# Out-degrees of a graph counted in the second edge pass instead of in the ranking stage; narrower slot one-hots in the permutation stage

**Profile.** How to read it: one execution, slowest core, us unless ns; L and a number is a source line. 1 busy time by engine, 2 the same in 40 slices (tenths; PEclk the granted TensorE clock), 3 DMA queues, 4 the chain that set the end, 5 groups by cost and what they waited for, 6 DMA issues and landing times. The chain is left out here.

```text
span 8095.7 us, 216702 instructions
## 1 busy us (share of the span) xinstructions
PE 6524.1 (81%) x58649; PEld 5543.9 (68%) x59048; DVE 6098.4 (75%) x20027; ACT 3205.9 (40%) x8786; POOL 4357.1 (54%) x5518
## 2 busy tenths in 40 slices
PE   5845687997788888888868978876988884997887
PEld 4845687655566666666667777765977774996775
DVE  7899666776777777777776777767877766887776
ACT  4833332333333333333235520005640005668995
POOL 0000455433777777777534567773667751667771
PEclk8965899999777777877789999998999996999996
DMA  0000676554344444444346877786877764887773
GB/s 25 2 2 1 174 199 182 147 149 130 103 107 106 106 107 106 107 106 106 93 158 246 287 236 208 208 186 216 338 283 208 208 179 136 339 338 208 208 208 117
DMA packets 675773, 1330.39 MB, mean 164 GB/s; under 512 B 123188, under 2 KB 181212, under 8 KB 675256
## 3 DMA queue, kind: packets, MB, share of 16 engines
q1 hardware_dynamic: 454279, 772.63, 28.8%
q0 software_dynamic: 199040, 544.46, 24.9%
q10 hardware_dynamic: 22196, 10.20, 0.4%
HBM read 849.12 MB, written 477.75 MB: 164 GB/s over the span
## 5 line engine op out<-in xcount | busy, mean ns | idle before, releaser
L1218 POOL DMA_INDIRECT GS<-t1d,KI x1564 | 1483.6, 949 | 516.5 <-issue 460.1
L1107 PE MATMUL PS<-w,GS 128*128 128x128 f32 x6128 | 794.4, 283 | 181.2 <-DVE AREA L1041 83.9
L1107 PE MATMUL PS<-w,AREA 128*128 128x128 f32 x6048 | 804.9, 283 | 153.6 <-DVE w L1000 55.8
L1107 PEld LDWEIGHTS PS<-w,GS 128*128 128x128 f32 x6128 | 729.9, 194 | 246.0 <-DVE w L1000 166.6
L1000 DVE TENSOR_TENSOR w<-PS,KI 128x512 f32<-128x512 f32 x964 | 666.6, 691 | 288.9 <-issue 270.5
L1107 PEld LDWEIGHTS PS<-w,AREA 128*128 128x128 f32 x6048 | 720.0, 191 | 238.6 <-DVE w L1000 141.2
L2644 PE MATMUL PS<-AREA 128*128 128x128 bf16 x13392 | 842.2, 220 | 20.6 <-ACT GS L2570 3.8
L2644 PEld LDWEIGHTS PS<-AREA 128*128 128x128 bf16 x13392 | 791.9, 98 | 76.1 <-DVE AREA L2619 5.2
L2619 DVE TENSOR_SCALAR AREA<-PS,w 128x1024 bf16<-128x1024 bf16 x558 | 715.9, 1284 | 159.3 <-DMA w<-dend 80.8
L1294 POOL DMA_INDIRECT keyd<-AREA x482 | 469.1, 973 | 650.6 <-ACT GS L1555 311.9
L2588 POOL TENSOR_TENSOR AREA<-AREA,w 128x192 int32<-128x192 int32 x1116 | 528.3, 504 | 471.9 <-PE PS L2644 293.2
(11 more groups left out here) (437 smaller groups left out, 13715.5 us busy)
## 6 DMA issues: line engine op xcount, KB each, us to landing
xbuf<-GS SPq DMA_DIRECT2D x558, 512.0 KB
XR<-in_edge_attr SPq DMA_DIRECT2D x780, 256.0 KB
pbuf<-AREA SPq DMA_DIRECT2D x482, 256.0 KB
w<-in_edge_attr SPq DMA_DIRECT2D x87, 512.0 KB
GS<-t1d,KI POOLq DMA_INDIRECT x1564
AREA<-in_edge_attr SPq DMA_DIRECT2D x43, 512.0 KB
AREA<-t2d ACTq DMA_DIRECT2D x121, 64.0 KB
GS<-xbuf,KI POOLq DMA_INDIRECT x484
```

What stands on the lines that cost most here:

```text
L1107: i = e.matmul(place(s % deep)[:, 0:128], feats(s)[0:m, r, 0:D], SELW[s % deep][0:m, width * r:width * r + 128], start=(r == 0), stop=(r = ...
L1218: e.indirect_dma_start(GS[0:m, s, r, 0:wide], None, table, bass.IndirectOffsetOnAxis(ap=idx[0:m, c:c + 1].bitcast(U32), axis=0)).then_inc( ...
```

**Timings so far.**

| | us |
|---|---|
| time before, median of 3 (8108.78 to 8111.11) | 8109.02 |
| the profiled execution: its time / its span | 8097.41 / 8095.7 |
| `p_rank`, Sign activations of L510: first to last start | 99.5 to 452.5 |
| `p_perm`, one-hots of L791: first to last start | 518.8 to 803.6 |
| `p_l1`, compares of L1748: first to last start | 2046.5 to 3995.2 |
| `p_rank`, VectorE one-hots of L536, 121 times: busy | 66.2 |
| `p_rank`, 110 to 450 us: VectorE idle until L626's matmuls / until L652's | 40.0 / 7.9 |
| `p_l1`, 2100 to 3990 us: GpSimd idle in its own issue / until TensorE frees a buffer | 443.9 / 15.8 |

**Computes.**

```
x = x + L0(h, edge_attr, ..., edge_index)      # each layer on h = relu(layernorm(x))
x = x + L1(h, edge_attr, src, dst, ...)        # attention: segment max, exp, segment sums over dst
x = x + L2(h, edge_index, ...)                 # uses out- and in-degrees
x = x + L3(h, edge_index, edge_weight, ...)
...
def L2(x, edge_index, W_src, b_src, W_dst, b_dst):
    row, col = edge_index[0], edge_index[1]                      # src, dst
    deg_out = segment_sum(ones, row, num_segments=n)             # the counts that move
    deg_in = segment_sum(ones, col, num_segments=n)
    w = inv_sqrt(deg_out)[row] * inv_sqrt(deg_in)[col]
    agg_fwd = segment_sum(w[:, None] * x[col], row, num_segments=n)
    agg_bwd = segment_sum(w[:, None] * x[row], col, num_segments=n)
    return 0.5 * (agg_fwd @ W_src.T + b_src) + 0.5 * (agg_bwd @ W_dst.T + b_dst)
```

**Modification.** The count of out-degrees leaves `p_rank` with all its operands. `p_lists` splits the sources of each block into high and low parts and stores them in device memory. In `p_l1`, SyncE loads these for three blocks at a time; for each block VectorE makes one one-hot of the high part (128x392, bf16), ScalarE makes four Sign activations of 128 elements, and TensorE adds four matmuls of 98 columns to a running sum in a PSUM bank. A last matmul turns the sum into counts, and they are read back in `p_l1_nodes` rather than in `p_post`. In `p_perm` the slot one-hots are 16 slots x 2 copies per column (416 elements) instead of 16 x 6 (1,248), and the product with the fields reads each pair three times. `p_l1`'s general branch, for wide blocks, gets the same operations.

```diff
+        HI, LO = (AB[:, 0, NR * (8 + 4 * i):NR * (12 + 4 * i)].bitcast(I32) for i in range(2))
+        LK = AB[:, 0, NR * 16:NR * 24]
+        lv = LK.rearrange("p (b t) -> p b t", t=8)
+        kw, ks = p.sem("kw"), p.sem("ks")
+
         @p.on("vector")
         def _(e):
-            e.tensor_copy(IDX, SF).then_inc(p.sem("ix"), 1)
-            e.wait_ge(p.sem("ix"), 1)
+            link = chain(e, p.sem("ix"))
+            link(e.tensor_copy(IDX, SF))
+            e.tensor_scalar(HI, IDX, 7, None, ALU.arith_shift_right)
+            link(e.tensor_scalar(LO, IDX, 127, None, ALU.bitwise_and))
+            e.tensor_copy(LK.bitcast(BF16).rearrange("p (b t d) -> p b t d", t=8, d=2)[:, :, 0:4, :],
+                          HI.rearrange("p (b r) -> p b r", r=4).unsqueeze(3).to_broadcast([128, NR, 4, 2]))
+            e.tensor_scalar(lv[:, :, 4:8], LO.rearrange("p (b r) -> p b r", r=4), -1.0, 0.5, ALU.mult, ALU.add).then_inc(kw, 1)
+
+        @p.on("sync")
+        def _(e):
+            e.wait_ge(kw, 1)
+            e.dma_start(srck, LK).then_inc(ks, 16)
+            e.wait_ge(ks, 16)
...
-        SG = [YT[:, 6370 + 448 * i:6818 + 448 * i].bitcast(BF16).rearrange("p (t k) -> p t k", k=128) for i in range(2)]
-        LO = [X0[:, 98 * NCK + 384 * i:98 * NCK + 384 * i + 384].bitcast(BF16).rearrange("p (t k) -> p t k", k=128) for i in range(2)]
...
-            for c in range(n):
-                if c % k5 == 2 or (c == n - 1 and c % k5 < 2):
-                    groups(c // k5)
-                if c >= 2:
-                    e.wait_ge(sgf[0], c - 1)
-                for t in range(TS_):
-                    k = e.activation(SG[c % 2][:, t, :], IO[:], ACT.Sign, bias=LOB[:, CT * c + t:CT * c + t + 1])
-                k.then_inc(sg, 1)
-            e.wait_ge(sgf[1], n)
-            e.activation(SX, PS[:, 4, 0:98], ACT.Copy, scale=0.5)
-            e.activation(SX2, PS[:, 5, 0:98], ACT.Copy).then_inc(sx, 1)
-            e.wait_ge(dq, 1)
-            e.activation(DT_[0:98, :], PS[0:98, 0, 0:128], ACT.Copy).then_inc(dc, 1)
+            for q in range(len(sets)):
+                groups(q)
+            e.wait_ge(cq, 3 * len(sets))
...
-            def low(c):
-                if c >= 2:
-                    e.wait_ge(sgf[1], c - 1)
-                e.tensor_tensor(LO[c % 2].rearrange("p t (a d) -> p t a d", d=2),
-                                IOB[:].rearrange("p (a d) -> p a d", d=2).unsqueeze(1).to_broadcast([128, TL, 64, 2]),
-                                WPD[:, CT * c + TS_:CT * c + CT, :].unsqueeze(2).to_broadcast([128, TL, 64, 2]), ALU.is_equal
-                                ).then_inc(lo, 1)
...
-                    e.wait_ge(sg, c + 1)
-                    for t in range(TS_):
-                        i = e.matmul(PS[:, 4, 0:98], SG[c % 2][:, t, :], OHA[c % (2 * k5)][:, t, :],
-                                     start=(c == 0 and t == 0), stop=(c == n - 1 and t == TS_ - 1))
-                    i.then_inc(sgf[0], 1)
-                    e.wait_ge(lo, c + 1)
-                    for t in range(TL):
-                        i = e.matmul(PS[:, 5, 0:98], LO[c % 2][:, t, :], OHA[c % (2 * k5)][:, TS_ + t, :],
-                                     start=(c == 0 and t == 0), stop=(c == n - 1 and t == TL - 1))
-                    i.then_inc(sgf[1], 1)
             for c in range(max(0, sets[-1][-1] + 1 - k5), n):
                 adds(c)
-            e.wait_ge(sx, 1)
-            e.wait_ge(gd, 1)
-            e.matmul(PS[0:98, 0, 0:128], SX, GD, start=True, stop=False)
-            e.matmul(PS[0:98, 0, 0:128], SX2, ID[:], start=False, stop=True).then_inc(dq, 1)
...
-                e.tensor_tensor(OH6[c % 2].rearrange("p t (a d) -> p t a d", d=2),
-                                KIB.rearrange("p (a d) -> p a d", d=2).unsqueeze(1).to_broadcast([128, CT, 48, 2]),
-                                LPD[:, k, :].unsqueeze(2).to_broadcast([128, CT, 48, 2]), ALU.is_equal).then_inc(h6, 1)
+                e.tensor_tensor(OHK[c % 2], KIB.rearrange("p (a d) -> p a d", d=2).unsqueeze(1).to_broadcast([128, CT, 16, 2]),
+                                LPD[:, k, :].unsqueeze(2).to_broadcast([128, CT, 16, 2]), ALU.is_equal).then_inc(h6, 1)
...
-                e.tensor_tensor(PAY[c % 3], OH6[c % 2].rearrange("p t (k f) -> p t k f", f=6),
-                                fv[:, c, :, :].unsqueeze(2).to_broadcast([128, CT, 16, 6]), ALU.mult).then_inc(py, 1)
+                e.tensor_tensor(PAY[c % 3].rearrange("p t k (f d) -> p t k f d", d=2),
+                                OHK[c % 2].unsqueeze(3).to_broadcast([128, CT, 16, 3, 2]),
+                                fv[:, c, :, :].rearrange("p t (f d) -> p t f d", d=2).unsqueeze(2).to_broadcast([128, CT, 16, 3, 2]),
+                                ALU.mult).then_inc(py, 1)
...
+            def source_keys(b, h, n=3):
+                e.dma_start(SK[h][:, 0:8 * n], srck[:, bass.ds(b * 8, 8 * n)]).then_inc(skl[h], 16)
+            source_keys(0, 0)
+            source_keys(3, 1)
...
+            with e.Fori(1, NIT) as it:
+                for s in range(UN):
+                    if s % 3 == 0:
+                        n = e.snap(it * UN + (s - 3))
+                        e.wait_ge(oa, n)
+                        e.wait_ge(sg, n)
+                        source_keys(it * UN + s, s // 3)
+                    e.wait_ge(bd, (it - 1) * UN + (s + off))
+                    one(it * UN + s, s)
+            e.wait_ge(oa, NBF - 3)
+            e.wait_ge(sg, NBF - 3)
+            source_keys(NBF, 0, 1)
...
+        def o_hot(e, b, s, r):
+
+            k = SK[s // 3][:, 8 * (s % 3):8 * (s % 3) + 4].bitcast(BF16).rearrange("p (r d) -> p r d", d=2)
+            e.wait_ge(skl[s // 3], r * 16 + 16)
+            e.wait_ge(oc, b + 1)
+            e.tensor_tensor(OA[s % 2][:].rearrange("p r (a d) -> p r a d", d=2),
+                            IOB[:, 0:98].rearrange("p (a d) -> p a d", d=2).unsqueeze(1).to_broadcast([128, 4, 49, 2]),
+                            k.unsqueeze(2).to_broadcast([128, 4, 49, 2]), ALU.is_equal).then_inc(oa, 1)
+
+        def o_sign(e, b, s, r):
+
+            e.wait_ge(skl[s // 3], r * 16 + 16)
+            e.wait_ge(oc, b + 1)
+            for i in range(4):
+                n = e.activation(SG[s % 2][:, i, :], IO[:], ACT.Sign, bias=SK[s // 3][:, 8 * (s % 3) + 4 + i:8 * (s % 3) + 5 + i])
+            n.then_inc(sg, 1)
+
+        def o_add(e, b, s):
+
+            e.wait_ge(oa, b + 1)
+            e.wait_ge(sg, b + 1)
+            last = isinstance(b, int) and b == NBF
+            m = TP if last else 128
+            for i in range(4):
+                n = e.matmul(PS[:, 6, 0:98], SG[s % 2][0:m, i, :], OA[s % 2][0:m, i, :], start=False, stop=last and i == 3,
+                             skip_group_check=True)
+            n.then_inc(oc, 1)
...
+
+                def v8(b, s, r, _):
+                    o_hot(e, b, s, r)
+                fast(e, [(v4, 1), (v2, 0), (v7, 2), (v1, -1), (v3, 0), (v5, 1), (v8, 0), (v6, 3)], begin, end)
                 e.wait_ge(bd, NR + 1)
...
-                fast(e, [(w4_, 1), (w2_, 0), (w5_, 2), (w3_, 0), (w1_, -1), (w6_, 2)])
+
+                def w7_(b, s, r, _):
+                    o_add(e, b, s)
+                fast(e, [(w4_, 1), (w2_, 0), (w5_, 2), (w3_, 0), (w1_, -1), (w6_, 2), (w7_, 1)])
...
-                fast(e, [(x2, 1), (x3, 1), (x1, -1), (x0, -2), (x4, 1)], begin)
+
+                def x5(b, s, r, _):
+                    o_sign(e, b, s, r)
+                fast(e, [(x2, 1), (x3, 1), (x1, -1), (x0, -2), (x4, 1), (x5, 0)], begin)
...
+            e.wait_ge(oc, NR + 2)
+            e.wait_ge(gd, 1)
+            e.activation(SXT, PS[:, 6, 0:98], ACT.Copy, scale=0.5).then_inc(sx, 1)
+            e.wait_ge(dq, 1)
+            e.activation(DT_, PS[0:98, 6, 128:256], ACT.Copy).then_inc(dc, 1)
```

More of the change, by code:

```diff
@@ L60, in gnn @@
     rngp = dram("rngp", (NCK, 8), I32)
+    srck = dram("srck", (128, NR * 8))
     keyd = dram("keyd", (128 * (NBQ + NPC), 5))
@@ L308, in gnn @@
     X0 = AREA[:, 0:NC]
-    TS_ = 7
     def p_lists():
@@ L326, in p_cells @@
         S, DI, AWC, COC, EWC, DF, CSF = (X0[:, CE * i:CE * i + CE] for i in range(7))
-        LOC = YT[:, 0:CE]
         SI_, DI_ = S.bitcast(I32), DI.bitcast(I32)
@@ L377, in _ @@
             link(e.tensor_scalar(DF[0:n], DF[0:n], mn[0:n, 0:1], None, ALU.subtract))
-            e.tensor_scalar(LOC[0:n, 0:128 * TS_], CSF[0:n, 0:128 * TS_], -1.0, 0.5, ALU.mult, ALU.add)
-            e.tensor_copy(LOC[0:n, 128 * TS_:CE], CSF[0:n, 128 * TS_:CE])
             link(e.scalar_tensor_tensor(out=COC[0:n], in0=DF[0:n], scalar=256.0, in1=CSF[0:n], op0=ALU.mult, op1=ALU.add))
@@ L409, in _ @@
             k = 0
-            for a in (AWC, COC, EWC, LOC):
+            for a in (AWC, COC, EWC):
                 if a is COC:
@@ L423, in _ @@
             k = 0
-            for t_ in (AWP, COP, EWE, WP):
+            for t_ in (AWP, COP, EWE):
                 for t in range(CT):
                     e.wait_ge(tp, k + 1)
```

(108 more changed lines are left out.)

**After the run.** New time over old: 1.0177, so slower.

The kernel after takes 8254.12 us (8244.61 to 8255.4, 4 runs), the kernel before 8108.9 us: ratio 1.0177, 95% interval 1.016 to 1.0195. It is slower by 145 us. The profiled execution has a span of 8253.0 us against 8095.7 us, 157.3 us more.

| stretch (us) | before | after | difference |
|---|---|---|---|
| start to first one-hot of the ranking (L528 / L521) | 101.1 | 112.7 | +11.6 |
| from there to the first permutation one-hot (L791 / L755) | 417.7 | 393.8 | -23.9 |
| first to last of those | 284.8 | 232.8 | -52.0 |
| from there to layer 1's first compare (L1748 / L1764) | 1242.9 | 1240.6 | -2.3 |
| first to last compare: layer 1's pass | 1948.7 | 2169.7 | +221.0 |

What follows compares the result with a forecast made beforehand. The prediction took layer 1's pass, held by GpSimd's gathers before, to be held by the TensorE, ScalarE and VectorE loop after. Sum: 8109 + 365 - 52 - 50 - 5 + 15 = 8382 us; predicted 8380, range 8200 to 8600 us.

Steps and rivals of the forecast that it cites:

- The gathers hide some 0.8 us of the loop: Layer 1's pass: GpSimd's gathers set 5.01 us a block; the TensorE, ScalarE and VectorE loop closes in 4.22 us at full clock.
- The signs enter the loop, about 1.1 us: Layer 1: four signs, 1.18 us, find 0.13 us free; block 5.3 us at full clock, near 5.5 with stalls at range loads.
- 5.95 us a block, +365 us: Layer 1's pass: block time taken with lower clock included, +0.94 us over 391 blocks.
- TensorE's four matmuls mostly fit into the wait: Layer 1: the added count matmuls mostly fit into the wait made by the late signs; no size given.
- VectorE's one-hot fits in: Layer 1: the added one-hot, about 0.35 us a block, mostly fits into the wait made by the signs.
- The permutation: Permutation stage: VectorE is busy throughout, and its slot one-hot shrinks from 795 ns to about 0.37 us: -52 us.
- The split and store of the source keys and the smaller cells stage: Serial split and store in the first stage, +15 us; less work in the cells stage, -5 us.
- The ranking: Ranking stage: ScalarE's 250 us and VectorE's 66 us go, but VectorE still waits for TensorE's counts: only -50 us.
- The other side: signs in the long wait, near 8015 us: Layer 1: signs fall into ScalarE's long wait for TensorE, gathers still set the pace; chance of a faster kernel 0.08.

**Why the prediction was right in direction and too high in size.**

**The main cause.** The kernel is 145 us slower (8254.1 against 8108.9 us) since layer 1's pass over the edges grew by 221 us, from 5.01 to 5.56 us a block, while the index stages in front gave only 65 us back. Two things make up nearly all of the 221 us, about half each when they are taken away in this order. The first is where ScalarE's four Sign activations stand: at the end of its list, ahead of a small exponential that TensorE waits for. With the signs only moved to the long wait in the middle of the list the kernel took 8146.6 us, some 102 us less, and with them left out altogether 8145.2 us, the same. The second is the four count matmuls on TensorE: with the signs moved and these matmuls left out as well it took 8038.3 us, another 108 us less, and a block was back at 5.04 us. The order matters: with the matmuls left out first and the signs late, the kernel took 8340.6 us, 92 us more than after, and moving the signs was then worth some 302 us.

**"The gathers hide some 0.8 us of the loop."** Right. GpSimd held the pass before, with 15.8 us of waiting for TensorE in 1890 us; after, it waited 265.9 us in 2050 us. The slack is a mean: a block took 4.02 us at TensorE's full clock and 5.80 us at the lower one, and the gathers took 5.01 us. (A block counts as at the full or at the lower clock if TensorE's matmuls at both of its ends ran at that level.)

**"The signs enter the loop, about 1.1 us."** Right in mechanism and too large. In blocks at the full clock TensorE's idle time for ScalarE rose from 0.34 to 1.05 us, and the median block from 4.02 to 4.80 us, by 0.78 us. The forecast set 5.3 us, 5.5 with the periodic stall, against a measured median of 4.80 and a mean of 5.00 us: it started from one block of 4.22 us instead of the median of 4.02, and added the whole delay, though a part of it replaced waits that TensorE had before in such blocks: 0.34 us for ScalarE and 0.16 us for VectorE.
The Trainium skill, "PSUM — Partial Sum Buffer", section "Engine vs sequencer instructions", says that the queues of ScalarE, VectorE and GpSimd are strict first in, first out. The move of one entry in ScalarE's list, worth 102 us with the work unchanged, agrees.

**"5.95 us a block, +365 us."** This term of the sum was sized 144 us too high: 5.56 us and +221 us were measured. The miss comes from the block at the full clock, 5.5 us against a mean of 5.00. For the lower clock the forecast added another 0.45 us, without working it out, and the pass as a whole lies 0.56 us above those 5.00 us; that this addition is near is luck, as its cause is another one than the signs. Blocks wholly at the lower level went from 5.80 to 6.27 us, by 0.47 us: TensorE was idle for 0.01 us in such a block before and for 0.00 us after, and the four count matmuls take 0.51 us there. With the signs moved such a block still took 6.26 us, and with the matmuls left out as well 5.81 us.

**"TensorE's four matmuls mostly fit into the wait."** Half right. At the full clock they did fit. At the lower one there was no wait, and they make up the 0.47 us; with them left out and the signs late, such a block stayed at 6.27 us all the same, as TensorE then waited 0.41 us for ScalarE. Block times at either level stayed the same, but 30 instead of 129 blocks ran at the full one, the granted clock in the pass fell from 0.75 to 0.68, and the kernel took 8340.6 us, 92 us more: in this wait the matmuls kept TensorE's clock up. Once the wait was gone they became a cost of 108 us.

**"VectorE's one-hot fits in."** Right: without it the kernel took 8266.5 us, no less.

**The stages in front.** The permutation was forecast at -52 us and measured -52.0 us in the trace; with this part alone the kernel took 8051.9 against 8102.0 us. It is that exact since VectorE is busy from end to end in that stage, and its one-hot fell from 795 to 361 ns. The split and store of the source keys and the smaller cells stage were forecast at +10 us together and measured +11.6 us. The ranking was forecast at -50 us and gave -23.9 us, so that this miss hid 26 us of the 144 us above. By the trace, with ScalarE's 250 us and VectorE's 66 us gone, VectorE and TensorE wait for each other; no run tested this apart. In the first row below VectorE waits for the matmuls that spread its last product, in the second these matmuls wait for VectorE's next product (kernel after, 120 to 440 us; VectorE waited 38.4 us for the same before), and TensorE's granted clock there is 0.88 where it was 1.00.

```profile
DVE AREA L536 <- PE PS L605: 76.9, 23, 3.6
...
PE PS L605 <- DVE GS L531: 48.2, 69, 1.3
```

**"The other side: signs in the long wait, near 8015 us."** With the signs in that wait the kernel took 8146.6 us. The forecast left out that TensorE's matmuls would then cost time; without them too it took 8038.3 us.

What stays open: the count matmuls' 108 us was measured as a whole. How much of it is their own time and how much is the clock (0.79 without and 0.75 with them) was not separated. Why the same matmuls raised the clock with the signs late and lowered it with the signs early is open too.

**What to carry to other kernels.**

Where in-order engines run a software pipeline, added work costs by its place in the list: put it just ahead of the instruction that waits longest (here ScalarE's L1760, 874 us of waiting for TensorE before the change), not ahead of the one that another engine waits for. Ask of every loop that hides behind a slower engine how much slack it has at either level of TensorE's clock, and charge the added work of each engine against it; here 0.35 us of matmuls a block on TensorE, with the signs out of the way, still cost 108 us and undid the gain of 65 us in the stages before. A stage where one engine is busy 100% pays back a saving on that engine in full; one where two engines wait for each other can pay back less than half (here 24 of VectorE's 66 us).

**What the runs showed of the hardware that was not expected.**

Taking matmuls away made the program slower. With the signs late, leaving out four 98-column bf16 matmuls a block (0.35 us at the full clock) took TensorE's busy share in the pass from 1795.73/2050 = 88% to 1661.01/1960 = 85%, lengthened its idle time in blocks at the full clock from 1.05 to 1.41 us, and lowered the granted clock from 0.75 to 0.68; only 30 blocks of 336 stayed at the full level, against 129 of 367. With the signs early, leaving out the same matmuls raised the clock from 0.75 to 0.79, though TensorE's busy share fell there too, from 1808.04/1960 = 92% to 1603.10/1860 = 86%, and its idle time in blocks at the full clock rose from 0.51 to 0.64 us. So neither of the two numbers alone tells which way the clock goes. The Trainium skill, "TensorE: Matmul & The Clock Gate", section "A second HAM failure mode: psum-queue depth-cycling", tells of another kernel, in which frequent short idle times between groups of matmuls made the clock swing between its two levels. The trace of the kernel with the signs late and without the count matmuls agrees: TensorE waited for ScalarE in every block of the pass (1.41 us on average in blocks at the full level, 0.41 us at the lower), and the clock went from the full level to the lower one 90 times in 336 blocks, one of these times behind an idle time of 1.37 us.
